# Local attention: the keys of eight of a unit's sixteen pixels as 64x64 products, scored image by image, in a new order of work

**Trace summary.** One profiled execution on the slowest core, in us unless ns is written; L12 is line 12 of the kernel. 1 busy time (PEld: TensorE's weight loads), 2 busy tenths in 40 slices (PEclk: granted clock), 3 DMA queues, 4 the chain that ended last, 5 costly groups with the idle time before them and its releaser, 6 DMA issues. The chain is left out here.

```text
span 1456.4 us, 54430 instructions
## 1 busy us (share of the span) xinstructions
PE 1340.8 (92%) x20655; PEld 1206.8 (83%) x20655; DVE 1120.5 (77%) x2500; ACT 1080.0 (74%) x5823; POOL 804.3 (55%) x767
## 2 busy tenths in 40 slices
PE   3799999999999999999998578998999999969998
PEld 3699999999999999999998477887999999955665
DVE  3889999999999899999899567654667777764554
ACT  6899999999999999999993165554667767745554
POOL 4488888888888888888885414311800010022221
PEclk9999999999999999999999799999999999988999
DMA  7422222222222222222400040041100000003343
GB/s 224 150 90 89 89 90 89 89 90 89 89 89 89 89 90 89 89 90 92 155 3 2 20 98 2 3 175 32 30 31 31 2 31 30 31 30 77 87 97 87
DMA packets 83958, 107.37 MB, mean 74 GB/s; under 512 B 70466, under 2 KB 73538, under 8 KB 74562
## 3 DMA queue, kind: packets, MB, share of 16 engines
q1 hardware_dynamic: 83426, 101.99, 22.8%
q10 hardware_dynamic: 288, 2.10, 0.4%
HBM read 87.30 MB, written 18.87 MB: 73 GB/s over the span
## 5 line engine op out<-in xcount | busy, mean ns | idle before, releaser
L424 ACT ACTIVATE x_bank<-x_bank 128x64 f32<-128x64 f32 x2048 | 422.4, 266 | 41.1 <-PE x_bank L508 41.0
L424 ACT ACTIVATION_READ_ACCUMULATOR x_bank<-x_bank 128x1 f32 x2048 | 400.8, 217 | 0.0
L552 PE MATMUL v_bank<-w_v,pixel 128*128 128x128 f32 x2048 | 295.4, 288 | 9.0 <-DVE wv L703 5.1
L364 POOL TENSOR_TENSOR wv<-wv 128x1024 f32<-128x1024 f32 (+2 forms) x192 | 280.4, 1460 | 37.9 <-DVE wv L703 27.8
L545 PE MATMUL k_bank<-w_k,pixel 128*128 128x128 f32 x2048 | 280.3, 285 | 4.8 <-DVE kq L655 4.7
L552 PEld LDWEIGHTS v_bank<-w_v,pixel 128*128 128x128 f32 x2048 | 263.0, 198 | 18.1 <-DVE wv L703 15.6
L545 PEld LDWEIGHTS k_bank<-w_k,pixel 128*128 128x128 f32 x2048 | 257.5, 197 | 10.4 <-DVE kq L655 5.7
L414 ACT ACTIVATE pixel<-x_half 128x256 f32<-128x256 f32 x512 | 204.3, 527 | 5.8 <-DMA x_half<-in_x 5.8
L350 POOL TENSOR_TENSOR f<-pixel 128x1024 f32<-128x1024 f32 x64 | 151.3, 2364 | 97.8 <-ACT pixel L414 97.7
L703 DVE TENSOR_TENSOR wv<-v_bank,weight 128x512 f32<-128x512 f32 x256 | 173.3, 677 | 36.5 <-PE v_bank L552 31.2
L508 PE MATMUL x_bank<-centre,pixel 64*64 64x64 f32 x8192 | 157.2, 227 | 26.2 <-ACT x_bank L424 16.6
(11 more groups left out here) (195 smaller groups left out, 2458.5 us busy)
## 6 DMA issues: line engine op xcount, KB each, us to landing
x_half<-in_x SPq DMA_DIRECT2D x62, 1024.0 KB, 5.4
tokens_buffer<-h_scratch SPq DMA_DIRECT2D x1, 6144.0 KB, 18.3
h_scratch<-tokens_buffer SPq DMA_DIRECT2D x6, 1024.0 KB, 3.9
res<-h_scratch SPq DMA_DIRECT2D x32, 192.0 KB, 2.7
out<-final SPq DMA_DIRECT2D x32, 192.0 KB, 2.3
h_scratch<-tokens_buffer SPq DMA_DIRECT2D x2, 2048.0 KB, 15.9
x_half<-in_x ACTq DMA_DIRECT2D x2, 1024.0 KB, 6.6
h_scratch<-in_txt SPq DMA_DIRECT2D x1, 2048.0 KB, 11.1
```

The costliest lines, as they stand in the source:

```text
L364: pool.tensor_tensor(s[:, 0:m], s[:, 0:m], s[:, m:2 * m], ALU.add).then_inc(agg_part, 1)
L424: last = act.activation(x_bank[img][:, n], x_bank[img][:, n], ACT.Square, accum_out=squares[slot % 2][:, group, img:img + 1])
L552: last = pe.matmul(v_bank[:, j, :], patches(slot, half, i, j), k.w_v[:], start=True, stop=True)
```

**Old kernel.**

- time, median of 3 runs: 1462.08 us (1459.28 to 1464.05)
- the profiled execution: 1458.42 us, its span 1456.4 us
- TensorE products busy, whole span: 1340.8 us (92%)
- VectorE: 1120.5 us (77%)
- ScalarE: 1080.0 us (74%)
- GpSimd: 804.3 us (55%)

**Reference program.**

```python
# x: (64, 64, 64, 64); s = 4, so 256 patches of n = 16 pixels per image; 8 heads of 8 channels
reduce_feats = x.mean((3, 5)).reshape(b, c, hw).transpose(0, 2, 1)            # mean of a patch
unf = x.transpose(0, 1, 2, 4, 3, 5).reshape(b, c, hw, n).transpose(0, 2, 3, 1)
q = _ln(reduce_feats, ln_q_w, ln_q_b) @ Wq.T
kv = _ln(unf, ln_kv_w, ln_kv_b) @ Wkv.T
k, v = (kv[0], kv[1])
attn = softmax(einsum('bhpd,bhpnd->bhpn', q * scale, k), axis=-1)
aggre = einsum('bhpn,bhpnd->bhpd', attn, v)
return reduce_feats + aggre @ proj_w.T + proj_b
```

**Change tried.** On TensorE the first two groups of keys (pixels 0 to 7) become one block, `keys_tiled`: for each pixel four 64x64 products (two images, two sides of the unit's patches), image 0 into the first bank, image 1 into the second. The centring block stands right behind it. On VectorE `score_image` takes one image's bank at a time in place of one group of four pixels. Pixels 8 to 15 go as before. The blocks of all three orders are moved. `tile_pair`, `root_step`, `weigh` and the others called are the old ones.

```diff
@@ scalar, body @@
-                        if pair_in(r - 1):
-                            normalise_text(r - 1, half)
                         if half and pair_in(r + 1):
                             patch_means(r + 1, nxt)
                         if pair_in(r + 2):
                             reorder(r + 2, at(slot, 2), half, 0)
+                        if pair_in(r - 1):
+                            normalise_text(r - 1, half)
                         if unit_in(u - 1):
                             exponential(u - 1)
-                        if pair_in(r + 2):
-                            reorder(r + 2, at(slot, 2), half, 1)
                         if pair_in(r + lag):
                             square_pixels(r + lag, ahead, other, 1, 0)
                         if pair_in(r + lag):
                             square_pixels(r + lag, ahead, other, 0, 0)
+                        if pair_in(r + 2):
+                            reorder(r + 2, at(slot, 2), half, 1)
...
+                        if pair_in(r + lag):
+                            square_pixels(r + lag, ahead, other, 0, 1)
                         if half and pair_in(r + 1):
                             move_queries(r + 1, nxt)
-                        if pair_in(r + lag):
-                            square_pixels(r + lag, ahead, other, 0, 1)
@@ tensor @@
+                by_image = [b[:].rearrange("p j (w c) -> p (j w) c", w=2) for b in k_bank]
+
+                def keys_tiled(u, slot, half):
+
+                    wait(pe, kq_done, 4 * u)
+                    for n in range(8):
+                        tile_pair(by_image, slot, half, n, k.w_k)
+                    for img in range(2):
+                        last[img].then_inc(k_mm, 1)
+
@@ tensor, body @@
                         if unit_in(u):
-                            keys(u, slot, half, 0)
-                        if unit_in(u):
-                            keys(u, slot, half, 1)
+                            keys_tiled(u, slot, half)
+                        if pair_in(r + lag):
+                            turn_pixels(r + lag, at(slot, lag), other, 0)
                         if unit_in(u - 1):
                             values(u - 1, prev, other, 0)
-                        if pair_in(r + lag):
-                            turn_pixels(r + lag, at(slot, lag), other, 0)
                         if unit_in(u):
                             keys(u, slot, half, 2)
                         if unit_in(u - 1):
                             values(u - 1, prev, other, 1)
                         if unit_in(u):
                             keys(u, slot, half, 3)
+                        if unit_in(u - 2):
+                            turn(u - 2)
                         if unit_in(u - 1):
                             values(u - 1, prev, other, 2)
-                        if unit_in(u - 2):
-                            turn(u - 2)
                         if pair_in(r + lag):
                             turn_pixels(r + lag, at(slot, lag), other, 1)
                         if unit_in(u - 2):
                             project(u - 2, at(slot, -1), half)
+                        if unit_in(u - 1):
+                            values(u - 1, prev, other, 3)
                         if half and pair_in(r + 1):
                             prepare_b(r + 1)
-                        if unit_in(u - 1):
-                            values(u - 1, prev, other, 3)
                         if half and pair_in(r + 1):
                             queries(r + 1)
@@ vector @@
+                def score_image(u, r, slot, half, img):
+
+                    dve.wait_ge(k_mm, 4 * u + 2)
+                    dve.wait_ge(q_ready, r + 1)
+                    dve.tensor_tensor(kq[:, 0:8, 64 * img:64 * img + 64], k_bank[img][:].rearrange("p j (w c) -> p (j w) c", w=2),
+                                      spread(q[slot % 2][:, half, 64 * img:64 * img + 64], 1, 8), ALU.mult).then_inc(kq_done, 1)
+
@@ vector, body: the order after (half: root steps 0 to 10 stand between these) @@
-   sum_scores 1, scale_logits, find_top, shift, score 0, weights, weigh 0, score 1, weigh 1, score 2,
-   denominators, invert, weigh 2, normalise_means, sum_scores 0, finish, score 3, measure, weigh 3
+   sum_scores 1, scale_logits, find_top, shift, score_image 0, weights, weigh 0, score_image 1, score 2, weigh 1,
+   denominators, invert, weigh 2, sum_scores 0, finish, normalise_means, score 3, measure, weigh 3
```

More of the change, by code:

```diff
@@ L748, in body @@
                             sum_scores(u - 1, 1)
+                        if last:
                             scale_logits(u - 1, prev, other)
+                        if last:
                             find_top(u - 1)
@@ L755, in body @@
                         if now:
-                            score(u, r, slot, half, 0)
+                            score_image(u, r, slot, half, 0)
                         if last:
@@ L760, in body @@
                             root_step(r + 1, nxt, 1)
-                            root_step(r + 1, nxt, 2)
                         if last:
@@ L764, in body @@
                         if half:
+                            root_step(r + 1, nxt, 2)
+                        if now:
+                            score_image(u, r, slot, half, 1)
+                        if half:
                             root_step(r + 1, nxt, 3)
                         if now:
-                            score(u, r, slot, half, 1)
+                            score(u, r, slot, half, 2)
+                        if last:
+                            weigh(u - 1, other, 1)
                         if half:
                             root_step(r + 1, nxt, 4)
+                        if half:
                             root_step(r + 1, nxt, 5)
+                        if last:
+                            denominators(u - 1)
+                        if half:
                             root_step(r + 1, nxt, 6)
                         if last:
-                            weigh(u - 1, other, 1)
-                        if now:
-                            score(u, r, slot, half, 2)
+                            invert(u - 1, other)
                         if half:
@@ L778, in body @@
                         if last:
-                            denominators(u - 1)
+                            weigh(u - 1, other, 2)
                         if half:
                             root_step(r + 1, nxt, 8)
+                        if now:
+                            sum_scores(u, 0)
+                        if half:
                             root_step(r + 1, nxt, 9)
+                        if half:
                             root_step(r + 1, nxt, 10)
-                        if last:
-                            invert(u - 1, other)
-                            weigh(u - 1, other, 2)
+                        if unit_in(u - 2):
+                            finish(u - 2, r - 1, half)
                         if half and pair_in(r + 1):
                             normalise_means(r + 1, nxt)
[L789 to L792, removed]
                         if now:
```

**After the run.** The kernel now needs 1.1% more time.

The changed kernel took 1478.01 us (median of 4 runs, 1474.52 to 1481.07), the kernel before 1461.72 us (4 runs beside them). The ratio is 1.0108, 95% interval 1.0096 to 1.0120: 16.3 us slower, where 32 us faster was forecast.

The account below looks back on a forecast made before the run. The prediction took TensorE to bound local attention's 11.76 us unit, with VectorE and ScalarE holding back part of the saving: 11.25 us a unit, 0.5 us saved times 64, 32 us, giving 1430 us, range 1414 to 1450 us.

Parts of the forecast that it names:

- TensorE is the narrowest engine and its blocks stand back to back, so its saving shortens the unit: Local attention: TensorE, busy 194.0 of 200 us, sets the 11.76 us unit; 0.75 us less work would need 11.0 us.
- ScalarE's work is only put in another order, and the orders cost nothing: ScalarE in local attention: its work is only reordered, so no time was added for the new order.
- Eight pixels' keys fall from 1.88 to 1.13 us: TensorE's key products: 32 products of 64x64 replace eight full ones, taking 0.75 us less per unit.
- A score by image costs what a score by group costs: Score of one image: still 512 elements per partition, so left at the present 681 ns.
- VectorE and ScalarE would hold back part, leaving 0.5 us a unit: Local attention: both would be 98% busy at 11.0 us, so the unit was estimated at 11.25 us, 0.5 us saved.
- The strongest way to slower: the tiled keys wait for the last score of the unit before: TensorE's tiled keys need both banks free; a score held up 1.22 us gives 1492 us; slower had chance 0.06.

**Why the prediction was wrong.**

The main cause of the loss: the new order put TensorE's transpose of GpSimd's weighted sum, which waits for GpSimd, ahead of a group of values that had filled that wait. Local attention is not set by TensorE's work alone, although TensorE was busy for 194.0 of 200 us. It repeats by a pair of units, 24.04 us before, and in the pair stands a closed chain: ScalarE's reorder of pixels, GpSimd's sums (10.5 us), TensorE's transpose and the centring block behind it, ScalarE's squares of that block and its order up to the next reorder. TensorE's part of it went from 1.71 to 2.53 us. Put back alone, the transpose's old place brought the changed kernel from 1478.0 to 1453.6 us; moved ahead alone in the kernel before, it took that from 1463.2 to 1486.9 us. With the new order and the old keys it was worth 23.4 us as well (1495.8 and 1472.4 us). The whole way from the kernel before is then: the 64x64 keys alone -2.7 us, the other new places with them -6.7 us, the transpose +24.4 us.

- *TensorE is the narrowest engine and its blocks stand back to back, so its saving shortens the unit.* This is the step that failed. With the 64x64 keys alone in the old order the kernel took 1460.3 us beside 1463.0, within the interval, where this step asks for some 32 us less. In the kernel before a pair held 22.6 us of TensorE's blocks (24.03 less 1.40 of waits), and the pair took 24.04. The waits of the kernel before already pointed to it: once a pair ScalarE waited 0.65 us for the centring block and GpSimd 2.0 us for ScalarE. The link that closes the ring showed no wait: the transpose started 0.11 us after GpSimd's sum was ready, behind the third values; the values before them had waited 0.32 us for VectorE. Which of these two near-equal paths held the pair with the 64x64 keys alone no run separates; there the sum was ready 0.06 us before the transpose (565.47 and 565.53), and the pair was 23.90 us. The Trainium skill, in Perfetto Trace Analysis, section Identifying the Most-Contended Engine, advises to find the engine with the highest occupancy and optimise it first, and warns that TensorE's matmul busy share is no good measure of how near it is to its limit. The trace agrees with the warning: 97% busy, and still 1.4 us of waits a pair. On the advice the measurement decides: 1.5 us a pair, 48 us in all, taken off that engine's work alone was worth 2.7 us. It was worth more where the other places were new: with the transpose in its old place the full keys took 1472.4 us and the 64x64 keys 1453.6, and with it in its new place 1495.8 and 1478.0 us.
- *ScalarE's work is only put in another order, and the orders cost nothing.* Wrong: the new orders of all three engines with the old products took 1495.8 us, 33 us more than before. The order was counted as free because it moves no work. It changes which block stands between two waits. With the old products the loss has two parts: the transpose, 23.4 us, and the other new places, 9.2 us (1472.4 beside 1463.2). In the second part ScalarE waited 0.64 us a pair for the first centring block, as its new order asks for the squares one reorder earlier, behind the full keys; with the 64x64 keys ahead of that block no such wait showed in the changed kernel. How the 9.2 us divide among the moves no run shows.
- *Eight pixels' keys fall from 1.88 to 1.13 us.* Right, and the block saved a little more than that: 1.01 us from start to start. The way into it took more: 0.64 us from the start of the queries' products to the keys (561.16 to 561.80) where it was 0.44 before (452.81 to 453.25). Over a pair TensorE's blocks without waits fell from 22.6 to 21.2 us (24.38 less 3.19), 1.4 where 1.5 was forecast. The Trainium skill says in TensorEngine Tiling (Array Packing), section Key Properties, that a change of tiling mode drains the engine; the 0.2 us more at each such start agrees with it.
- *A score by image costs what a score by group costs.* Right: 680 and 681 ns.
- *VectorE and ScalarE would hold back part, leaving 0.5 us a unit.* Neither was the limit by its work: in the changed kernel VectorE was busy for 176.5 of 200 us and waited 19.8 us for values. The terms were also a little low. 34 reductions in 200 us had been taken for 17 units of 11.76 us, but the repeat of the kernel before is 24.04 us a pair, 12.02 a unit. By that VectorE's 183.0 of 200 us are 11.0 us a unit and ScalarE's 182.3 are 10.96, where 10.76 and 10.73 had been counted, so a unit of 11.0 us would have left VectorE no time to wait at all.
- *The strongest way to slower: the tiled keys wait for the last score of the unit before.* It had the right sign by a wrong mechanism: among the changed kernel's waits from 400 to 600 us there is none of the tiled keys for a score.
- *The size of the loss.* It arose in local attention: over 30 pairs, from GpSimd's first sum of features to its sixty-first, the changed kernel took 740.3 us and the kernel before 723.0, 17.3 us more. 28 steady pairs of 24.38 where they were 24.04 make 9.5 of these. Some 8 us are in single pairs that took 0.5 to 1.9 us more than 24.38. They come with gaps of TensorE that the last part tells of; no run isolated them.

The new order wasn't bad in all. With the transpose put back it is the better one for the 64x64 keys: 1453.6 us against 1460.3 in the old order, and ScalarE's part of the chain is shorter (11.25 us beside 11.71): it no longer waits 0.86 us a pair for the queries, and waits 0.38 us for their transpose in its place.

**What to carry to other kernels.**

When several engines are over 85% busy in fixed orders, follow one period of the trace from wait to wait until it closes on itself, and look at each link whether a second path arrives within a few tenths of a us. What is saved outside the ring that holds the period is worth next to nothing, here 2.7 us of 48, and it comes to count only when that ring changes. A block that does not need the result of another engine belongs ahead of an instruction that waits for it, not behind it. Cost a reordering like an added instruction: one swap of two neighbours was worth 24 us in both directions, more than the 3 to 19 us of the products that were the point of the change.

**What the runs showed of the hardware that was not expected.**

- TensorE stopped within or just behind dense runs of 64x64 products with nothing to wait for that the profile shows. Timeline of the changed kernel, TensorE's loads; the third row is the centring block of the second going on:

```profile
424.05 1.05 PEld L508 LDWEIGHTS k_bank<-w_k,pixel 64*64 64x64 f32 x64
425.63 0.96 PEld L508 LDWEIGHTS x_bank<-centre,pixel 64*64 64x64 f32 x56 [0.53 <-issue]
428.17 0.31 PEld L508 LDWEIGHTS x_bank<-centre,pixel 64*64 64x64 f32 x8 [1.58 <-issue]
```

  The block broke off after 56 of its 64 loads for 1.58 us. The 0.53 us ahead of it are another thing, though the profile names no releaser for them either: they recur once a pair, and they end within 0.1 us of the moment at which ScalarE has read the last square of the block before (425.56 and 425.63; 549.37 and 549.44), whose bank this block overwrites. From 60 us to the end of the stage there were eight gaps like the one of 1.58 us, of 0.63 to 2.06 us, in the changed kernel, three with the transpose put back, two with the products alone, four with the first centring block put back behind the first values, and none over 0.6 us in the four kernels with full keys, whatever their order. The instructions of the program grew from 54430 to 60574. Instructions that arrive late would fit, but it stays unproved: packets of the instruction queue stand in the 3 to 5 us up to each of the five gaps looked at, but four of its 16 KB packets moved in 26 us (450 to 476) in either kernel, and no run changed the number of instructions alone. The Trainium skill describes in Runtime: NRT & Kernel Launch, section Instruction fetch mechanics, a fetch by DMA in blocks that is mostly hidden; if that is the cause here, it was not hidden in these places.
- Behind that gap the granted clock fell for some 3 us, after TensorE had stood idle from 427 to 428 us: it was 0.56 of full speed from 428 to 429 us and 0.50, the lower of the levels of 1.2 and 2.4 GHz, from 429 to 431. The eight value loads and the eight key loads behind the gap took 1.78 and 1.61 us, where eight take 1.02. The gap of 2.06 us that ended at 744.76 shows the same (0.50 from 746 to 748 us). So a gap can cost more than its own length.
